# Rows to DRAM and back by indirect DMAs, and a weight slab from a register address, beside a four-layer kernel

## The diff under test

The lists of all five engines are new; they hold the same pieces in another interleaving, and in addition `rX` and `rY` once for each group on POOL and `sl` once for each group on SP. The store `rX` of a group writes 512 rows of `p_normed` to DRAM by four indirect DMAs (128 rows of 512 bytes each, the row numbers from an SBUF tile); `rY` reads them back by four more into `rows_back`. ScalarE now waits, before it writes `p_normed` again, until the store of the group before has landed. `sl` reads a column number from SBUF into a register of SP and loads 128 columns of the second network's last weights (64 KB) from there; TensorE waits for this slab and runs one more 128 x 128 x 128 f32 matmul ahead of the transposition of the gates. The gates' semaphore `gates_spread` becomes two, used in turn.

```diff
@@ start of the lists, one line of each @@
-s_score:0 af:1 s_centre:2 s_rt0:3 ap:45 s_w1_f0_0:0 s_w1_f0_1:1 af:2 ap:30 af:2 s_rt1:1 s_w1_f1_0:2 s_w1_f1_1:1
+s_score:0 af:1 s_centre:2 ap:34 s_rt0:5 s_w1_f0_0:0 s_w1_f0_1:1 af:2 ap:50 af:2 s_rt1:1 s_w1_f1_0:2 s_w1_f1_1:1
...
 POOL_ORDER = """
-s_mask s_rt1_one aR aR aP aR aP aR aP aR pR aR pR aP aP aR pR pR aR aP bR bP bR bP qR aP aR pR qR bR bP aP pR qP
+s_mask s_rt1_one aR aR aP aR aP aR aP aR pR aR pR rX aP rY pR rX aR rY aP rX pR rY bR aR rX bP rY bR aP bP qR bR
...
 SP_ORDER = """
-xi ji s_load0 xi ji xi s_load1 ji xi ji xi xi xi xi xi ji ji ji ji ji qd qs qd qs xo xi ji qd xo qs xi xo xi qd
+xi ji s_load0 xi ji xi s_load1 ji xi ji sl xi xi xi xi xi ji ji ji ji ji sl qd qs ji sl qd qs xo xi sl qd xo qs
...
+        rows_dram = nc.dram_tensor("rows_dram", [T, D], F32, kind="Internal").ap()
+        row_of = sb("row_of", [P, GB], I32)
+        slab_of = sb("slab_of", [P, E1], I32)
+        slab = sb("slab", [P, D])
+        slab_in = sem("slab_in")
+        rows_back = sb("rows_back", [P, GB, D])
+        rows_out, rows_in = sem("rows_out"), sem("rows_in")
...
             def p1_gates(g, b):
                 bank = take(b, "q", "gates", g)
                 pe.wait_ge(p1["link"], nth(g, 19, p1["LINKS"]))
+                pe.wait_ge(slab_in, 16 * (g + 1))
+                M(bank[:, 2 * P:3 * P], slab[:, :], ident[:, :], start=True, stop=True)
...
             def gates_store(g):
                 sp.wait_ge(p1["gates_copied"], g + 1)
-                again(sp, p1["gates_spread"], 16 * (g + 1) - 1, 32)
+                if g >= 2:
+                    sp.wait_ge(gates_spread[g % 2], 16 * (g // 2))
...
+            def slab_load(g):
+                if g == 0:
+                    sp.wait_ge(fills_done, 1)
+                again(sp, p1["gates_flipped"], g, 1)
+                first = sp.value_load(slab_of[0:1, g % E1:g % E1 + 1], min_val=0, max_val=H1 - D)
+                sp.dma_start(slab[:, :], f1_w3[:, bass.DynSlice(first, D)]).then_inc(slab_in, 16)
...
+            sp.wait_ge(rows_in, 16 * GB * GROUPS)
...
+            G.iota(row_of[:, :], pattern=[[P, GB]], base=0, channel_multiplier=1)
+            G.iota(slab_of[:, :], pattern=[[P, E1]], base=0, channel_multiplier=0)
...
+            def rows_store(g):
+                pool.wait_ge(norm["p"]["normed_ready"], g + 1)
+                if g > 0:
+                    pool.wait_ge(rows_in, 16 * GB * g)
+                for b in range(GB):
+                    G.indirect_dma_start(rows_dram[:, :], bass.IndirectOffsetOnAxis(ap=row_of[:, b:b + 1], axis=0),
+                                         norm["p"]["normed"][:, b, :], None).then_inc(rows_out, 16)
+
+            def rows_load(g):
+                pool.wait_ge(rows_out, 16 * GB * (g + 1))
+                for b in range(GB):
+                    G.indirect_dma_start(rows_back[:, b, :], None, rows_dram[:, :],
+                                         bass.IndirectOffsetOnAxis(ap=row_of[:, b:b + 1], axis=0)).then_inc(rows_in, 16)
...
                     act.wait_ge(q["shift_ready"], g + 1)
                     again(act, q["flipped"], g, 1)
+                    if k == "p" and g > 0:
+                        act.wait_ge(rows_out, 16 * GB * g)
...
-                    dve.wait_ge(p1["gates_spread"], 16 * (g + 1))
+                    dve.wait_ge(gates_spread[g % 2], 16 * (g // 2 + 1))
```

More of the change, by code:

```diff
@@ L30 @@
[L30 to L39, removed]
@@ new lines @@
+ar:3 as:4 ar:0 as:5 aq:3 s_b2:2 am:1 aq:4 ap:05 af:3 am:2 ap:14 af:3 ar:0 as:5 pf:2 pr:3 aq:0 pt:1 am:4 ap:52
+ar:3 u0:0 as:1 u1:4 u2:3 pf:1 d0 u3:2 pr:5 u4:0 d1 u5:4 d2 d3 pt:1 u6:3 u7:2 d4 d5 d6 aq:5 af:0 d7 u0:4 pf:1
+dt:3 am:2 ap:50 bf:3 pr:4 ar:2 bp:13 d0 u1:2 u2:4 u3:0 pt:5 d1 u4:2 u5:4 d2 d3 u6:5 u7:0 pf:2 d4 d5 pr:4 d6 d7
+af:5 u0:0 dt:1 u1:3 pt:2 bf:4 u2:5 u3:1 br:0 bp:24 d0 bs:3 u4:5 as:0 d1 u5:1 d2 d3 u6:3 u7:5 ar:0 br:2 d4 d5
+bs:4 d6 d7 bq:1 as:2 u0:0 bm:3 dt:5 u1:4 u2:1 bf:2 bq:3 bp:52 bm:3 u3:0 d0 u4:4 qf:1 d1 br:3 u5:2 qh:5 bs:0 v0:1
@@ new lines @@
+v1:3 d2 qf:4 qr:2 d3 u6:0 qh:5 v2:4 bq:2 u7:1 qr:3 bm:5 d4 d5 d6 d7 dt:0 bf:2 qg:4 m0:1 m1:5 v3:0 v4:3 aq:2
+bp:40 am:2 qt:3 aq:0 br:4 ap:23 bs:0 am:4 af:0 ar:2 qg:3 as:4 ap:20 m2:3 v5:1 w0 w1 w2 m3:5 m4:4 qf:3 pf:1 m5:0
+w3 w4 w5 qh:2 v0:5 wt:4 qr:0 v1:3 pr:1 bq:2 v2:4 m0:0 m1:5 v3:3 m2:2 v4:1 qt:0 bm:4 pf:5 v5:2 pt:3 w0 w1 w2 m3:0
+m4:1 v0:4 m5:3 w3 w4 w5 v1:5 qg:2 v2:0 qf:1 wt:3 pr:4 m0:2 m1:5 qh:3 v3:1 v4:0 qr:4 qt:3 pt:1 aq:0 ar:3 af:4
+u0:1 am:0 as:3 u1:4 u2:1 u3:0 d0 m2:3 v5:2 w0 w1 w2 m3:5 m4:3 v0:4 m5:2 qg:1 w3 w4 w5 v1:0 v2:5 wt:3 m0:1 ap:24
@@ new lines @@
+qt:3 d1 m1:0 v3:5 v4:3 aq:2 u4:4 u5:5 am:2 d2 d3 ar:3 w0 m2:4 v5:5 w1 w2 m3:2 m4:1 u6:0 u7:3 pf:4 m5:5 w3 pr:2
+w4 w5 d4 d5 wt:1 pt:0 d6 d7 af:3 u0:5 dt:4 ap:21 u1:0 bf:3 u2:4 u3:5 bp:30 d0 u4:1 d1 u5:2 d2 d3 br:4 u6:5 bs:0
+u7:3 pf:1 as:2 ar:4 d4 pr:0 d5 d6 d7 af:5 u0:3 dt:2 pt:1 u1:0 u2:4 bf:5 u3:1 bq:2 d0 bp:35 bm:0 u4:2 d1 br:4
+aq:3 u5:5 d2 bs:0 d3 am:1 as:3 ap:42 u6:0 u7:5 qf:3 d4 d5 d6 qh:1 d7 bq:0 v0:5 qr:3 bm:2 dt:4 v1:1 v2:0 aq:5
+ar:3 bf:2 af:4 pf:2 u0:1 bp:54 pr:0 am:3 ap:21 u1:0 u2:3 d0 d1 qg:0 qf:1 m0:2 m1:3 v3:0 qh:1 d2 qr:1 v4:4 qt:5
@@ new lines @@
+u3:0 pt:1 u4:5 u5:4 d3 u6:1 u7:0 br:5 pf:4 d4 bs:1 d5 m2:5 v5:2 w0 w1 w2 m3:3 m4:1 qg:5 v0:0 m5:2 w3 w4 w5 v1:4
+bq:3 wt:5 v2:1 m0:2 bm:0 m1:3 v3:4 v4:5 qt:1 pr:0 d6 d7 as:4 ar:1 af:5 u0:0 dt:4 w0 qf:2 bf:3 m2:5 v5:4 bp:13
+qh:2 w1 w2 qr:5 br:0 m3:4 m4:2 bs:1 v0:3 m5:0 w3 w4 w5 v1:5 v2:4 wt:2 pt:1 as:0 u1:3 u2:5 u3:1 d0 u4:2 d1 qg:4
+m0:0 m1:3 v3:5 v4:1 u5:4 bq:2 d2 d3 qt:5 aq:1 bm:2 u6:5 u7:1 am:2 aq:4 d4 d5 ap:52 d6 d7 am:1 qf:4 dt:0 m2:3 w0
+bf:1 v5:0 qh:3 w1 w2 bp:25 qr:4 m3:1 m4:3 pf:0 m5:4 w3 w4 w5 v0:1 v1:3 wt:4 pr:0 v2:1 af:4 u0:3 u1:0 ap:41 u2:2
@@ new lines @@
+u3:5 qg:3 m0:0 m1:1 v3:4 v4:3 br:2 pt:5 d0 u4:4 bs:2 d1 u5:5 d2 d3 u6:3 u7:2 pf:4 d4 d5 d6 bq:5 d7 qt:3 pr:2
+bm:0 dt:5 m2:1 v5:3 w0 bf:4 w1 m3:2 bp:05 w2 m4:4 m5:1 qf:3 w3 ar:2 br:0 w4 qh:5 bs:4 w5 qr:3 v0:0 wt:1 v1:2
+as:5 pt:4 ar:3 af:1 v2:0 u0:4 u1:1 as:5 u2:2 u3:3 d0 u4:0 d1 u5:4 d2 d3 qg:5 m0:1 m1:2 v3:3 v4:0 qt:4 u6:5 d4 d5
+bq:4 u7:3 u0:0 bm:4 aq:4 d6 u1:5 d7 am:4 m2:3 dt:0 v5:1 w0 bf:2 qf:5 w1 bp:43 w2 qh:0 m3:2 m4:1 qr:5 m5:3 br:4
+w3 w4 bs:0 w5 pf:2 v0:1 wt:5 v1:3 pr:4 aq:0 ap:52 v2:1 am:0 af:3 u2:4 u3:2 qg:5 m0:1 m1:0 v3:3 v4:5 bq:4 pt:2 d0
@@ new lines @@
+pr:0 as:3 ar:1 d6 d7 af:4 u0:3 dt:0 u1:1 pt:4 d0 bf:0 u2:3 bq:4 bp:10 m2:2 bm:5 v5:4 br:3 w0 w1 w2 bs:0 m3:1
+m4:2 u3:5 as:3 u4:4 m5:0 w3 w4 qf:1 w5 aq:2 d1 wt:5 u5:0 qh:3 v0:4 bq:2 qr:1 v1:5 bm:3 v2:0 am:2 aq:4 ap:13 d2
+d3 am:5 u6:2 u7:4 d4 d5 d6 qf:0 af:1 u0:3 d7 pf:5 u1:2 qg:4 dt:1 qh:0 m0:4 m1:5 bf:1 qr:0 v3:3 bp:12 v4:0 d0
+pr:3 d1 u2:0 u3:3 d2 u4:0 pt:1 u5:2 m2:4 v5:1 d3 ap:53 br:0 u6:4 bs:2 u7:1 pf:0 d4 d5 pr:3 d6 d7 af:5 u0:2 dt:4
+u1:1 qt:0 bq:3 qg:4 bf:5 d0 w0 w1 w2 m3:0 m4:3 bm:2 m5:4 w3 w4 w5 bp:51 v0:0 wt:3 v1:2 qt:4 ar:1 pt:5 br:3 d1
@@ new lines @@
+qf:0 v2:1 bs:3 m0:4 m1:2 v3:5 qh:3 v4:0 m2:1 qr:4 v5:3 w0 w1 w2 m3:2 m4:5 v0:1 v1:0 as:4 m5:3 w3 w4 w5 bq:2 v2:5
+wt:1 ar:3 bm:4 u2:0 u3:2 u4:1 aq:4 as:5 am:3 qg:4 m0:0 m1:2 v3:5 v4:3 qt:4 u5:1 d2 d3 qf:4 ap:53 d4 d5 qh:1 aq:4
+u6:3 u7:5 qr:1 pf:4 d6 d7 pr:3 m2:5 dt:1 v5:0 w0 bf:2 w1 w2 bp:45 m3:1 m4:3 v0:0 m5:2 w3 w4 w5 v1:1 v2:3 br:2
+wt:0 qg:4 m0:5 bs:1 m1:2 v3:4 v4:0 qt:3 pt:1 am:3 ar:1 af:4 u0:0 bq:1 as:3 u1:4 bm:1 u2:3 u3:0 d0 d1 ap:14 u4:3
+m2:0 v5:5 w0 qf:2 w1 w2 m3:0 m4:5 qh:3 m5:1 w3 qr:4 w4 w5 v0:2 v1:0 wt:5 aq:3 u5:1 v2:4 am:2 ar:5 d2 d3 u6:3
@@ new lines @@
+u7:0 pf:1 d4 d5 pr:4 d6 d7 af:5 qg:2 m0:3 dt:0 m1:1 v3:4 bf:5 v4:2 pt:0 u0:5 u1:4 bp:02 d0 u2:5 u3:4 ap:02 d1
+u4:5 u5:4 br:0 d2 d3 bs:2 m2:3 v5:0 qt:1 as:5 ar:2 d4 u6:3 u7:1 w0 w1 w2 m3:0 m4:5 pf:2 d5 bq:4 m5:3 w3 w4 w5
+bm:1 pr:0 wt:5 aq:2 d6 d7 am:3 af:4 dt:1 u0:2 u1:5 bf:0 u2:3 qf:1 bp:40 d0 u3:2 qh:1 v0:0 v1:4 br:5 pt:3 u4:2
+qr:1 bs:5 v2:0 as:3 d1 u5:4 ap:51 d2 d3 u6:2 u7:0 pf:3 d4 d5 pr:4 d6 d7 af:1 u0:5 dt:2 u1:0 u2:3 bq:4 qg:1 bf:2
+d0 bm:4 bp:15 m0:2 m1:0 v3:3 v4:4 br:1 qt:5 d1 d2 bs:3 u3:1 pt:5 ar:4 qf:3 as:4 d3 u4:5 aq:1 u5:4 qh:2 m2:1 v5:3
@@ new lines @@
+qr:0 w0 w1 w2 m3:5 bq:2 m4:4 m5:1 bm:3 w3 w4 w5 v0:0 v1:5 wt:2 am:4 v2:1 ap:30 aq:2 u6:5 u7:1 d4 qg:4 d5 qf:2
+m0:4 d6 d7 m1:5 qh:0 dt:3 v3:1 v4:2 bf:3 qr:0 qt:3 pf:1 am:3 bp:20 pr:1 ar:3 w0 m2:4 v5:5 w1 w2 m3:0 m4:2 v0:1
+m5:4 w3 w4 w5 br:3 v1:5 qg:0 bs:2 wt:4 v2:1 m0:3 pt:0 as:2 af:4 m1:5 v3:0 v4:1 qt:4 u0:0 bq:2 u1:4 u2:1 bm:2
+u3:0 d0 aq:4 u4:2 ap:10 w0 m2:4 v5:3 w1 w2 qf:5 m3:2 m4:0 am:1 qh:4 m5:3 w3 qr:2 w4 w5 v0:5 v1:0 wt:1 ar:4 d1
+v2:3 u5:2 d2 d3 u6:5 u7:1 pf:0 d4 d5 pr:4 d6 d7 qg:3 m0:2 m1:5 dt:1 v3:0 v4:4 bf:3 qt:1 pt:0 af:3 u0:1 bp:40
@@ new lines @@
+u1:3 d0 u2:1 u3:0 ap:43 d1 u4:1 br:0 d2 d3 m2:2 bs:3 v5:4 w0 w1 w2 m3:5 m4:0 as:1 ar:2 m5:3 w3 bq:4 w4 w5 bm:5
+u5:0 wt:1 u6:3 u7:2 pf:4 aq:5 d4 d5 pr:1 am:0 d6 d7 qf:3 af:2 pt:5 dt:4 u0:1 ap:02 bf:5 qh:4 v0:3 v1:5 bp:14
+qr:0 u1:2 v2:3 u2:1 u3:4 d0 u4:5 d1 u5:0 d2 d3 br:2 u6:3 bs:1 u7:4 pf:5 as:0 d4 d5 pr:2 d6 d7 af:1 qg:3 m0:4
```

(47 more changed lines are left out.)

288 lines of the change are left out of this document (103 added, 185 removed).

## What the kernel has to compute

```python
def reference(x, adj, ...):
    x = x + _L0_gnn_ref(_layernorm(x, axis=-1), adj, L0_gnn_W, L0_gnn_a)
    x = x + _L0_ffn_ref(_layernorm(x, axis=-1), L0_ffn_router_w, L0_ffn_router_b, L0_ffn_W1, ...)
    x = x + _L1_gnn_ref(_layernorm(x, axis=-1), adj, L1_gnn_W, L1_gnn_a, L1_gnn_bias)
    x = x + _L1_ffn_ref(_layernorm(x, axis=-1), L1_ffn_router_w1, L1_ffn_router_b1, ...)
    return x

def _L0_ffn_ref(x, router_w, router_b, W1, b1, W2, b2):
    logits = xf @ router_w.T + router_b
    idx = jnp.argmax(logits, axis=-1)
    h = jax.nn.relu(jnp.einsum('nd,ndh->nh', xf, jnp.take(W1, idx, axis=0)) + jnp.take(b1, idx, axis=0))
    out = jnp.einsum('nh,nhd->nd', h, jnp.take(W2, idx, axis=0)) + jnp.take(b2, idx, axis=0)
    return jax.nn.relu(out).reshape(x.shape)

def _L1_ffn_ref(...):
    expert_logits = jax.nn.softmax(jax.nn.relu(features @ router_w1 + router_b1) @ router_w2 + router_b2, axis=-1)
    top_w, top_i = jax.lax.top_k(expert_logits, 2)
    routing_weights = jax.nn.softmax(top_w, axis=-1)
    h1 = jax.nn.relu(jnp.einsum('bsd,edh->bseh', features, expert_w1) + expert_b1)
    h2 = jax.nn.relu(jnp.einsum('bseh,ehf->bsef', h1, expert_w2) + expert_b2)
    expert_out = jnp.einsum('bsef,efo->bseo', h2, expert_w3) + expert_b3
    return jnp.sum(jnp.take_along_axis(expert_out, top_i[:, :, :, None], axis=2) * routing_weights[..., None], axis=2)
```

## Baseline

| what | before |
|---|---|
| median of the runs | 1337.64 us |
| profiled execution, its own time | 1338.33 us |
| its span | 1336.4 us |
| PE busy (share, matmuls) | 1284.5 us (96%, 6618) |
| PEld busy | 947.8 us (71%) |
| DVE busy | 1073.2 us (80%) |
| ACT busy | 755.1 us (57%) |
| POOL busy | 287.6 us (22%) |
| chain that ended last | PE 92%, DVE 3%, ACT 2%, issue 1%, DMA 1%, POOL 0% |
| DMA queues | q1 78.44 MB, 17.5% of 16 engines |

### Profiler output for the unedited kernel

The page is one execution under the profiler, slowest core; times in us unless marked ns, Lnnn a source line. Parts: engine busy times, 40 slices in busy tenths (PEclk is TensorE's granted clock), DMA queues, the critical chain, the costliest instruction groups (busy, mean ns, idle before and its releaser), DMA issues.

```text
span 1336.4 us, 24077 instructions
## 1 busy us (share of the span) xinstructions
PE 1284.5 (96%) x6618; PEld 947.8 (71%) x6706; DVE 1073.2 (80%) x3656; ACT 755.1 (57%) x1992; POOL 287.6 (22%) x789
## 2 busy tenths in 40 slices
...
DMA packets 60801, 80.32 MB, mean 60 GB/s; under 512 B 3965, under 2 KB 56061, under 8 KB 56574
## 3 DMA queue, kind: packets, MB, share of 16 engines
q1 hardware_dynamic: 59662, 78.44, 17.5%
...
## 4 chain that ended last, share of the span: by engine, by line
PE 92%; DVE 3%; ACT 2%; issue 1%; DMA 1%; POOL 0%; ACTq 0%; SPq 0%; DVEq 0%; POOLq 0%
PE f_out L792 13%; PE bank L675 13%; PE bank L678 11%; PE bank L676 11%; PE f_out L675 5%; PE bank L586 4%; PE f_out L678 4%; PE f_out L676 4%; PE bank L637 4%; PE bank L707 3%; PE bank L648 2%; PE bank L624 2%; PE bank L659 2%; PE bank L695 2%; PE bank L735 2%; PE bank L571 2%
## 5 line engine op out<-in xcount | busy, mean ns | idle before, releaser
L1124 ACT ACTIVATE f_hi<-bank 128x512 fp32r<-128x512 f32 x256 | 150.7, 599 | 124.6 <-PE bank L678 124.3
L1504 DVE SCALAR_TENSOR_TENSOR f_lo<-bank,f_hi 128x512 fp32r<-128x512 f32 x256 | 172.9, 682 | 39.4 <-ACT f_hi L1124 36.6
L792 PE MATMUL f_out<-f_gated,w_full 128*128 128x512 f32 x384 | 186.4, 604 | 7.2 <-DVE f_gated L1534 5.7
L1143 ACT ACTIVATE f_hi<-bank 128x512 fp32r<-128x512 f32 x192 | 113.9, 597 | 111.4 <-PE bank L678 105.0
L1534 DVE SCALAR_TENSOR_TENSOR f_gated<-bank,minus_b,gate_all 128x512 f32<-128x512 f32 x192 | 139.5, 744 | 25.3 <-PE bank L678 20.1
L1520 DVE SCALAR_TENSOR_TENSOR f_lo<-bank,f_hi 128x512 fp32r<-128x512 f32 x192 | 130.7, 683 | 31.2 <-ACT f_hi L1143 30.7
L675 PE MATMUL bank<-p_hi,w_f_hi 128*128 128x512 f32 x256 | 149.2, 583 | 0.6 <-DVE x L1384 0.6
L675 PE MATMUL f_out<-f_hi,w_f_hi 128*128 128x512 f32 x256 | 115.9, 453 | 0.0
L792 PEld LDWEIGHTS f_out<-f_gated,w_full 128*128 128x128 f32 x384 | 70.7, 193 | 53.5 <-issue 41.5
L678 PE MATMUL f_out<-f_lo,w_f_hi 128*128 128x512 f32 x256 | 101.5, 397 | 0.0
L678 PE MATMUL bank<-p_lo,w_f_hi 128*128 128x512 f32 x256 | 101.2, 395 | 0.0
(11 more groups left out here) (227 smaller groups left out, 3057.2 us busy)
## 6 DMA issues: line engine op xcount, KB each, us to landing
...
```

The costliest lines, as they stand in the source:

```text
L792: M(f1_out[:, :], w3_full[:, columns(e)], turn(f1["gated"], n)[:, :], start=False, stop=e == E1 - 1).then_inc(f1["down_done"], 1)
L1124: S.activation(turn(f0["hi"], n)[:, :], bank_of["u", c, g][:, :], ACT.Relu)\
L1143: S.activation(turn(f1["hi1"], n)[:, :], bank_of["v", e, g][:, :], ACT.Relu)\
L1504: V.scalar_tensor_tensor(turn(f0["lo"], n)[:, :], bank_of["u", c, g][:, :], 0.0, turn(f0["hi"], n)[:, :].bitcast(F32), ALU.max, ALU.subtra ...
```

## Measured

Run time went up by 2.9%.

| what | before | after |
|---|---|---|
| median of the runs | 1337.64 us | 1375.95 us |
| profiled execution's span | 1336.4 us | 1374.7 us |
| PE busy | 1284.5 us | 1301.3 us |
| DVE, ACT busy | 1073.2, 755.1 us | 1078.2, 755.1 us |
| POOL busy | 287.6 us (22%) | 542.9 us (39%) |

The kernel after takes 1375.95 us (two runs, 1375.38 and 1376.53). The ratio to before is 1.0286, with a 95% interval of 1.0242 to 1.0331: 38.3 us slower.

A forecast was written before the change was run, and what follows sets the result against it. The prediction took TensorE to bound the kernel and summed 1337.6 + 8.7 (added matmuls) + 3 (waits in the middle) + 4 (start) = 1353.3, about 1353 us, with a range of 1343 to 1385.

The forecast's parts named there:

- The order of the lists: All five engines' lists: the new order was counted as neutral, adding 0 us.
- The rows: POOL's indirect DMAs: they make TensorE wait, 3 us in the middle and 4 us at the start.
- 4 at the start: Start of the kernel: POOL's deviations end the chain there and few groups are under way, so 4 us don't hide.
- the one of 3 us: Middle of the kernel: TensorE's waits for late POOL pieces add 3 us, most lateness staying behind its queue.
- The price for one indirect DMA: Issue on POOL: estimated at 1.01 us each, taken from a_rstd, POOL's slow small operation.
- POOL's added time: POOL over the whole kernel: 8 us of issuing for each group, 259 us in all.
- POOL's pieces behind the DMAs: Inverse deviations and attention terms on POOL: they come later by several us, mostly hidden behind TensorE's queue.
- The slab: TensorE: 32 added matmuls at 0.27 us cost 8.7 us, with no wait for the slab's load.
- The way to the other side: POOL: indirect DMAs above 2 us each give about 1400 us; chance of slower by over 2% is 0.30.

## Looking back

### Why the prediction was wrong

The change made the kernel 38.3 us slower (1337.64 to 1375.95 us). The main cause is twofold: the new order of the lists, and POOL's waits for its own DMAs to land. With the new order alone (and the split gates' semaphore), with no indirect DMA, slab or matmul added, the kernel already takes 1354.2 us, 16.5 us over before; the interval of that run is 10 to 20 us. With the slab and its matmul it takes 1360.4 us, 6.2 us more, and with the indirect DMAs on top 1375.95 us, another 15.6 us. Without the slab the indirect DMAs add 24.1 us to the new order (1378.3 us), so the split between rows and slab holds for this order of adding them.

**The order of the lists: the step that failed.** The prediction counted the new order as neutral, with no reason given; it measured 16.5 us. TensorE was idle for only 6.7 us in the 1200 us of the middle, so there was next to no slack in which a worse meeting of the engines could hide. With the new order alone the idle time there is 16.4 us. It comes in small waits: until 152.73, 154.23, 155.87 and 161.50 us TensorE waits 0.78, 0.87, 1.01 and 0.57 us, on ScalarE, VectorE and once on nothing shown, never on POOL. Which engine's list does it isn't settled; no run takes over a part of the lists.

**The rows: right mechanism, wrong size.** The prediction put 7 us on them, 3 for TensorE's waits in the middle and 4 at the start; they cost 15.6 us beside the slab, and next to nothing at the start, where TensorE's idle time is 28.2 us with them and 27.6 without. The term that was too small is the one of 3 us: the idle time in the middle is 24.7 us with the rows and 15.8 without, 8.9 us more, and the low clock behind such waits (below) adds some 5 us. The price for one indirect DMA, 1.01 us, was near (0.97 us, with 0.30 us to the next), and so was POOL's added time, 259 us against 255.3 (542.9 - 287.6). That POOL's pieces behind the DMAs come late was right too; that most of it stays behind TensorE's queue holds for the time POOL is held, and not for the landings. With POOL held for nearly as long by small operations and no DMA, the kernel took 1360.9 us, as without the rows. With the DMAs in place and the loads reading what the group before had stored, so that they don't wait for the store just issued, it took 1367.3 us. So 8.7 us are the wait for that landing, and 6.4 us stay. The traces name part of these: in that kernel a store still waits for the loads before it to land, up to 2.53 us, and TensorE waits 2.30 us behind it. No run takes this wait away, so the 6.4 us are not split between it, the DMAs' somewhat longer hold on POOL (5.0 against 4.2 us for four) and their effect on other transfers.

The landing is slow just where it hurts. The median is 2.3 us, but one ends 6.7 us after its issue (769.17 to 775.90 us). What was issued beside that store, in SyncE's timeline of the kernel after:

```profile
769.37 0.34 SPq L866 DMA_DIRECT2D gate_all<-gates_dram  x1
```

And the share of the DMA engines that is busy (last columns: PEclk, DMA share, GB/s), POOL's rows of the same kernel:

```profile
768.00:770.00 2.00, 1.70 (x2) 1.00 0.33 105
770.00:772.00 2.00, 1.39 (x3) 1.00 0.87 270
772.00:774.00 2.00, 0.00 (x0) 1.00 0.98 375
774.00:776.00 2.00, 0.10 (x1) 1.00 0.43 178
```

The gates' load of 1.5 MB was issued 0.2 us after POOL's last store began, and the engines are 98% busy from 772 to 774 us. The gates' loads of 228.60 and 932.64 us meet a store in the same way, and POOL waits 2.26 and 3.70 us for it there. The Trainium skill, page "DMA: Bandwidth & Descriptors", section "Issuing engines are not separate DMA queues", says that transfers started by any engine end up on the same 16 DMA engines and interleave there; this trace agrees, 6.7 us against 2.3. The store's own bytes are not what makes it slow: with 8 of each row's 128 elements stored, POOL waits 4.22 us at this place, against 4.42. That the gates' load makes the landing slow is read from the rows; no run took that load away.

**The slab: near, in part by luck.** Forecast were 8.7 us and no wait. It costs 6.2 us with the rows absent; TensorE's busy time grows by 7.6 us (1286.24 to 1293.87). The price was read from a transposition, one record of 0.27 us, and the added matmul is two such records. They overlap, and the next matmul begins 0.22 us after the pair: 32 x 0.22 = 7.1 us. One record too few and the overlap left out nearly cancel. That nothing waits for the slab was right, since each is asked for right after the last was used. With the whole change put into the lists of before by rule, its load directly ahead of the gates' store, TensorE waited 15.5 us for it. With the rows present, leaving the slab out gained nothing (1378.3 us). The likely reason is that the matmul then runs in time in which TensorE would wait anyway: it has 79.6 us of idle time without the slab and 73.4 with it. So 6.2 is the slab's cost beside the lists alone and not in the whole.

**The way to the other side** asked for more than 2 us for each indirect DMA. They took 0.97 us, and the time still went beyond 2%, mainly by the lists and the landings.

**Behind some waits the clock adds its own.** TensorE's clock after the wait of 2.53 us in the kernel after:

```profile
780.00:782.00 2.00, 0.02 (x1) 1.00 0.21 66
782.00:784.00 2.00, 2.00 (x9) 0.64 0.00 0
784.00:786.00 2.00, 2.00 (x5) 0.51 0.00 0
```

After the 2 us in which TensorE does nothing the granted clock is 0.64 and 0.51 of full, close to the lower of its two levels (1.2 and 2.4 GHz), for two slices: (1 - 0.64) x 2 + (1 - 0.51) x 2 = 1.7 us lost behind a wait of 2.5 us. The same follows the waits that end at 157.85, 320.49 and 945.92 us, 6.8 us in the four, and none is in before's middle. It doesn't follow every wait: behind one of 1.66 us that ends at 647.40 us the granted clock stays at 1.00, and with the loads reading the group before's rows so it does behind one of 2.30 us. The page "TensorE: Matmul & The Clock Gate" of the Trainium skill, section "What's actually happening", says that the clock is halved or full by how busy TensorE has been recently; the rows agree. These stretches count as busy time. So of the 16.7 us that TensorE's busy time grew by, 7.6 are the slab's and up to 6.8 the clock's.
